# Fp4 rounding by half a step and a bit mask instead of a large addend

### Which function is being tuned?

```python
FP4_MAX, FP8_MAX = 6.0, 448.0
_FP4_VALS = [0.0, 0.5, 1.0, 1.5, 2.0, 3.0, 4.0, 6.0]
_FP4_MIDS = [0.25, 0.75, 1.25, 1.75, 2.5, 3.5, 5.0]

def fake_quant_nvfp4(x, global_scale):
    xb = x.reshape(..., 16)                                  # blocks of 16
    amax = max(abs(xb), axis=-1, keepdims=True)
    sc = clip(amax / FP4_MAX * global_scale, 0.0, FP8_MAX)
    sc8 = sc.astype(float8_e4m3fn).astype(float32)
    dq = sc8 / global_scale
    a = clip(abs(xb) / where(dq == 0, 1, dq), 0.0, FP4_MAX)
    q = sign(xb) * _FP4_VALS[digitize(a, _FP4_MIDS)]         # the step that the change rewrites
    return q * dq

def nvfp4_linear(x, w, s_in):
    s_w = FP8_MAX * FP4_MAX / max(abs(w))
    return fake_quant_nvfp4(x, s_in) @ fake_quant_nvfp4(w, s_w).T

hidden = silu(nvfp4_linear(x, gate_w, s_in)) * nvfp4_linear(x, up_w, s_in)   # 1024 wide
x = x + nvfp4_linear(hidden, down_w, s_in_down)
```

### Which lines change?

The values are scaled into a range in which the fp4 code stands in the upper bits of a float32 word. ScalarE reads the upper 16 bit halves of the words as int16 (every second 16 bit element), adds 32, which is half a step, and writes packed int16. VectorE takes these two at a time as int32 and masks them by a bitwise and: 1024 words for 2048 values. The clip and the multiply stay, with powers of two moved into constants. The order of the calls changes with it. Scaling becomes an instruction with two multiplications.

```diff
-        q_magic = level1[...][:, 0:T * D // 2].bitcast(BF16)
+        q_high = q_val.bitcast(I16).rearrange("p (n h) -> p n h", h=2)[:, :, 1]
+        q_step = level1[...][:, 0:T * D // 2].bitcast(I16)
...
-            def magnitude(i, part):
+            def half_step(i, part):
                 act.wait_ge(scaled_ready, i + 1)
-                act.activation(q_magic[:, part], q_val[:, part], ACT.Abs, scale=FP4_MAGIC).then_inc(magic_ready, 1)
+                act.activation(q_step[:, part], q_high[:, part], ACT.Identity, bias=HALF_STEP).then_inc(stepped, 1)
...
             def scale_to_fp4(src, rcp, part=ALL_OF_Q):
-                dve.tensor_tensor(q_val[:, part]..., src..., rcp..., ALU.mult).then_inc(scaled_ready, 1)
-            def add_magic(i, part=ALL_OF_Q):
-                dve.wait_ge(magic_ready, i + 1)
-                step(dve.scalar_tensor_tensor(out=q_val[:, part], in0=q_magic[:, part], scalar=FP4_MAGIC,
-                                              in1=q_val[:, part], op0=ALU.max, op1=ALU.add))
-            def take_magic(part=ALL_OF_Q):
-                step(dve.scalar_tensor_tensor(out=q_bf16[:, part], in0=q_magic[:, part], scalar=FP4_MAGIC,
-                                              in1=q_val[:, part], op0=ALU.max, op1=ALU.subtract, reverse1=True))
+                dve.scalar_tensor_tensor(out=q_val[:, part]..., in0=src..., scalar=HALF_WAY, in1=rcp...,
+                    op0=ALU.mult, op1=ALU.mult).then_inc(scaled_ready, 1)
+            def cut_to_code(i, part=ALL_OF_Q):
+                dve.wait_ge(stepped, i + 1)
+                step(dve.tensor_scalar(q_bf16[:, part].bitcast(I32), q_step[:, part].bitcast(I32), TWO_CODES, None,
+                                       ALU.bitwise_and))
...
@@ the loop over the chunks @@
-                add_magic(5 + 2 * c, tile[0])
+                cut_to_code(5 + 2 * c, tile[0])
+                cut_to_code(5 + 2 * c + 1, tile[1])
                 if more:
-                    add_magic(5 + 2 * c + 1, tile[1])
                     hidden(4 * c + 6)
                     settle()
-                    take_magic()
+                    clip_q()
                     hidden(4 * c + 7)
+                    settle()
+                    times_fp8(5 + c, hid_fp4, hid_fp4_ready, tile[0])
+                    times_fp8(5 + c, hid_fp4, hid_fp4_ready, tile[1])
                     chunk_max(c + 1)
                     settle()
-                    clip_q()
                     limit_blocks(1)
                     settle()
-                    times_fp8(5 + c, hid_fp4, hid_fp4_ready, tile[0])
                     magic_of_blocks(blk_scale[:, :], blk_magic[:, :])
                     settle()
-                    times_fp8(5 + c, hid_fp4, hid_fp4_ready, tile[1])
                     finish_blocks(1)
```

More of the change, by code:

```diff
@@ L22 @@
 I32 = mybir.dt.int32
+I16 = mybir.dt.int16
 ALU = mybir.AluOpType
@@ L45 @@
 NEARLY_ONE = 1.0 - 2.0 ** -21
-FP4_MAGIC = 1.1 * 2.0 ** 22
+HALF_WAY = 2.0 ** -63
+FP4_UNIT = 2.0 ** -126
+FP8_UNIT = 2.0 ** 118
+UNITS_LEFT = 2.0 ** 16
+HALF_STEP = 32.0
+TWO_CODES = 0xFFC0FFC0 - 2 ** 32
 FP8_MAGIC, FP8_LEAST = 0.99 * 2.0 ** 20, 1.2 * 2.0 ** 14
@@ L165, in perceiver_layer @@
         q_val = sorted4[:, :, :, :].rearrange("p t s c -> p (t s c)")[:, 0:T * D]
-        q_magic = level1[:, :, :, :].rearrange("p t s c -> p (t s c)")[:, 0:T * D // 2].bitcast(BF16)
+        q_high = q_val.bitcast(I16).rearrange("p (n h) -> p n h", h=2)[:, :, 1]
+        q_step = level1[:, :, :, :].rearrange("p t s c -> p (t s c)")[:, 0:T * D // 2].bitcast(I16)
         q_bf16 = low8[:, :, :, :].rearrange("p t s c -> p (t s c)")[:, 0:T * D // 2].bitcast(BF16)
@@ L253, in perceiver_layer @@
         fp8_spread = sem("fp8_spread")
-        magic_ready = sem("magic_ready")
+        stepped = sem("stepped")
         hid_done = sem("hid_done")
@@ L562, in spread_fp8 @@
                 act.activation(dst.rearrange("p (b j) -> p b j", j=16),
-                               fp8.rearrange("p (b o) -> p b o", o=1).broadcast_to([P, fp8.shape[1], 16]), ACT.Copy)\
+                               fp8.rearrange("p (b o) -> p b o", o=1).broadcast_to([P, fp8.shape[1], 16]), ACT.Copy,
+                               scale=FP8_UNIT)\
                     .then_inc(fp8_spread, 1)
@@ L584, in _ @@
             sums_to_sbuf(BATCH - 1)
-            magnitude(0, slice(0, T * D))
+            half_step(0, slice(0, T * D))
             def mixed_to_sbuf(m):
@@ L603, in _ @@
             xhat2_quad(1)
-            magnitude(1, slice(0, T * D))
+            half_step(1, slice(0, T * D))
             rstd_guess(2)
@@ L623, in _ @@
                     if t == 2:
-                        magnitude(2, slice(0, T * D))
+                        half_step(2, slice(0, T * D))
             act.preload_act_table_set(NAT_LOG_EXP)
@@ L665, in _ @@
             spread_fp8(3, x_fp4[:, 0:T * D // 2], blk_fp8[:, 0:P // 2])
-            magnitude(3, slice(0, T * D // 2))
+            half_step(3, slice(0, T * D // 2))
             normalise(4, x_hat3)
             spread_fp8(4, x_fp4[:, T * D // 2:T * D], blk_fp8[:, P // 2:P])
-            magnitude(4, slice(T * D // 2, T * D))
+            half_step(4, slice(T * D // 2, T * D))
             rows_oct(0)
@@ L679, in _ @@
                 for u in range(2):
-                    magnitude(5 + 2 * c + u, slice(u * HIDDEN, (u + 1) * HIDDEN))
+                    half_step(5 + 2 * c + u, slice(u * HIDDEN, (u + 1) * HIDDEN))
                 if more:
@@ L1039, in finish_blocks @@
                 round_fp8(blk_scale[:, part], blk_magic[:, part], blk_fp8[:, part])
-                then(dve.tensor_scalar(blk_rcp[:, part], blk_fp8[:, part], in_undo[:, which:which + 1], TINY,
+                then(dve.tensor_scalar(blk_rcp[:, part], blk_fp8[:, part], in_undo[:, which:which + 1], TINY / HALF_WAY,
                                        ALU.mult, ALU.max))
@@ L1045, in scale_to_fp4 @@
             def scale_to_fp4(src, rcp, part=ALL_OF_Q):
[L1047 to L1050, removed]
-            def add_magic(i, part=ALL_OF_Q):
-                dve.wait_ge(magic_ready, i + 1)
-                step(dve.scalar_tensor_tensor(out=q_val[:, part], in0=q_magic[:, part], scalar=FP4_MAGIC,
-                                              in1=q_val[:, part], op0=ALU.max, op1=ALU.add))
-            def take_magic(part=ALL_OF_Q):
-                step(dve.scalar_tensor_tensor(out=q_bf16[:, part], in0=q_magic[:, part], scalar=FP4_MAGIC,
-                                              in1=q_val[:, part], op0=ALU.max, op1=ALU.subtract, reverse1=True))
+                dve.scalar_tensor_tensor(
+                    out=q_val[:, part].rearrange("p (b j) -> p b j", j=16), in0=src.rearrange("p (b j) -> p b j", j=16),
+                    scalar=HALF_WAY, in1=rcp.rearrange("p (b o) -> p b o", o=1).broadcast_to([P, rcp.shape[1], 16]),
+                    op0=ALU.mult, op1=ALU.mult).then_inc(scaled_ready, 1)
[3 more added lines that the diff above has]
+                                       ALU.bitwise_and))
             def clip_q(part=ALL_OF_Q):
-                step(dve.tensor_scalar(q_bf16[:, part], q_bf16[:, part], FP4_MAX, -FP4_MAX, ALU.min, ALU.max))
+                step(dve.tensor_scalar(q_bf16[:, part], q_bf16[:, part], FP4_MAX * FP4_UNIT, -FP4_MAX * FP4_UNIT,
+                                       ALU.min, ALU.max))
             def times_fp8(i, dst, finished, part=ALL_OF_Q):
@@ L1214, in _ @@
             settle()
-            step(dve.tensor_scalar(in_undo[:, :], in_scale_inv[:, :], NEARLY_ONE, None, ALU.mult))
+            step(dve.tensor_scalar(in_undo[:, :], in_scale_inv[:, :], NEARLY_ONE / HALF_WAY, None, ALU.mult))
             def key_values(b):
@@ L1249, in _ @@
             then(dve.reciprocal(w_scale_inv[:, :], w_scale[:, :]))
-            step(dve.tensor_scalar(w_undo[:, :], w_scale_inv[:, :], NEARLY_ONE, None, ALU.mult))
-            step(dve.tensor_scalar(out_scale[:, 0:2], w_scale_inv[:, 0:2], in_scale_inv[:, 0:1], None, ALU.mult))
-            then(dve.tensor_scalar(out_scale[:, 2:3], w_scale_inv[:, 2:3], in_scale_inv[:, 1:2], None, ALU.mult))
+            step(dve.tensor_scalar(w_undo[:, :], w_scale_inv[:, :], NEARLY_ONE / HALF_WAY, None, ALU.mult))
+            step(dve.tensor_scalar(out_scale[:, 0:2], w_scale_inv[:, 0:2], in_scale_inv[:, 0:1], UNITS_LEFT,
+                                   ALU.mult, ALU.mult))
+            then(dve.tensor_scalar(out_scale[:, 2:3], w_scale_inv[:, 2:3], in_scale_inv[:, 1:2], UNITS_LEFT,
+                                   ALU.mult, ALU.mult))
             each = lambda a: a[:, :].rearrange("p (w o) -> p w o", o=1).broadcast_to([P, 3, P])
@@ L1264, in _ @@
             then(dve.tensor_tensor(w_rcp[:, :, :], w_fp8[:, :, :], each(w_undo), ALU.mult))
-            then(dve.tensor_scalar(w_rcp[:, :, :], w_rcp[:, :, :], TINY, None, ALU.max))
+            then(dve.tensor_scalar(w_rcp[:, :, :], w_rcp[:, :, :], TINY / HALF_WAY, None, ALU.max))
```

(50 more changed lines are left out.)

### What does the profiler show before the change?

The page is one execution under the profiler, slowest core; times in us unless marked ns, Lnnn a source line. Parts: engine busy times, 40 slices in busy tenths (PEclk is TensorE's granted clock), DMA queues, the critical chain, the costliest instruction groups (busy, mean ns, idle before and its releaser), DMA issues.

```text
span 529.8 us, 6014 instructions
## 1 busy us (share of the span) xinstructions
PE 402.4 (76%) x1877; PEld 309.4 (58%) x1880; DVE 481.7 (91%) x779; ACT 358.1 (68%) x943; POOL 15.8 (3%) x32
## 2 busy tenths in 40 slices
PE   2987749999988988888898857499899962455534
PEld 2876638887776876777687746388644431122322
DVE  5698989999999999999999999997986775999994
ACT  2479598998987798798789866655362475535541
POOL 3002500000000000000000000000000000000000
PEclk9998779999999999999999997699899995877766
DMA  7932002112211220221121120210000000000000
GB/s 244 364 108 79 0 2 74 45 42 80 80 40 41 79 72 10 79 81 38 43 79 47 35 79 4 77 79 2 0 0 1 1 1 1 0 0 20 21 19 21
DMA packets 27102, 27.65 MB, mean 52 GB/s; under 512 B 1216, under 2 KB 26816, under 8 KB 27072
## 3 DMA queue, kind: packets, MB, share of 16 engines
q1 hardware_dynamic: 26704, 27.27, 15.7%
q0 software_dynamic: 224, 0.01, 0.0%
q10 hardware_dynamic: 144, 0.00, 0.0%
HBM read 26.22 MB, written 1.05 MB: 51 GB/s over the span
## 4 chain that ended last, share of the span: by engine, by line
DVE 66%; PE 22%; ACT 8%; issue 2%; DMA 1%; SPq 0%; ACTq 0%
DVE focus_words L1121 6%; DVE focus_words L1107 6%; DVE mask L1179 6%; PE bank L876 6%; PE bank L730 5%; PE bank L794 3%; DVE merge L1155 3%; DVE level L1130 3%; DVE sorted L1137 3%; DVE sorted L1138 3%; DVE level L1131 3%; DVE sorted L1055 3%; DVE low L1060 3%; PE bank L702 2%; DVE amax L1016 2%
## 5 line engine op out<-in xcount | busy, mean ns | idle before, releaser
L794 PE MATMUL bank<-ctx_words,focus_words 128*128 128x257 f32 x512 | 120.3, 395 | 32.8 <-ACT focus_words L491 32.8
L730 PE MATMUL bank<-WkT,rows_T 128*128 128x256 f32 x512 | 125.7, 396 | 24.1 <-ACT rows_T L402 24.1
L794 PEld LDWEIGHTS bank<-ctx_words,focus_words 128*128 128x128 f32 x512 | 99.6, 197 | 50.9 <-ACT focus_words L491 36.3
L730 PEld LDWEIGHTS bank<-WkT,rows_T 128*128 128x128 f32 x512 | 98.5, 198 | 40.8 <-ACT rows_T L402 28.2
L480 ACT ACTIVATE focus_words<-focus_words,shift,ff 128x256 f32<-128x256 f32 x136 | 79.7, 588 | 0.6
L491 ACT ACTIVATE focus_words<-focus_words,row_scale 128x256 f32<-128x256 f32 x136 | 56.2, 503 | 32.5 <-DVE row_scale L1123 32.5
L402 ACT ACTIVATE rows_T<-bank 128x512 f32<-128x512 f32 x76 | 42.2, 599 | 22.8 <-PE bank L702 22.8
L447 ACT ACTIVATE focus_words<-bank 128x256 f32<-128x256 f32 x136 | 50.2, 384 | 6.8 <-PE bank L730 5.6
L1107 DVE SCALAR_TENSOR_TENSOR focus_words<-focus_words,key_and,key_xor 128x2048 int32<-128x2048 int32 x17 | 39.9, 2345 | 2.5 <-ACT focus_words L447 2.5
L1179 DVE TENSOR_TENSOR mask<-focus_words,fifth 128x2048 bf16<-128x2048 f32 x17 | 38.8, 2285 | 0.1
L1121 DVE TENSOR_TENSOR focus_words<-focus_words,mask 128x2048 f32<-128x2048 f32 x17 | 38.1, 2242 | 0.0
(11 more groups left out here) (182 smaller groups left out, 673.1 us busy)
## 6 DMA issues: line engine op xcount, KB each, us to landing
ctx_words<-in_ctx_dram SPq DMA_DIRECT2D x32, 512.0 KB, 3.7
ctx_words<-in_L_ffn_gate_w_dram SPq DMA_DIRECT2D x2, 1024.0 KB, 7.6
ctx_words<-in_L_ffn_up_w_dram SPq DMA_DIRECT2D x2, 1024.0 KB, 8.6
xs<-in_x_dram SPq DMA_DIRECT2D x4, 256.0 KB, 5.0
ctx_words<-in_L_ffn_down_w_dram SPq DMA_DIRECT2D x2, 512.0 KB, 9.5
ctx_words<-in_L_ffn_down_w_dram SPq DMA_DIRECT2D x1, 1024.0 KB, 4.6
out_dram<-xs SPq DMA_DIRECT2D x4, 256.0 KB, 2.2
focus_words<-in_L_attn_W_qkv_dram SPq DMA_DIRECT2D x1, 768.0 KB, 8.3
```

Of the source, the lines that this page charges most:

```text
L730: ins = pe.matmul(proj_bank[m][:, t * D:(t + 1) * D], rows_T[:, m % 2, 2 * t + k, :], WT[:, k, :], start=(k == 0), stop=(k == KT - 1))
L794: ins = pe.matmul(sum_bank[k][:, 0:GW], expo[slot][:, t, k * P:(k + 1) * P], ctx_ring[:, s, t, :], start=(s == 0 and t == 0), stop=(s == P ...
```

### What were the times without the change?

| what | value |
|---|---|
| profiled execution | 531.53 us, span 529.8 us |
| busy over the span: TensorE, VectorE, ScalarE | 76%, 91%, 68% |
| 366.5 to 379.5 us, end of the attention: VectorE busy, TensorE busy | 12.62 of 13.0, 10.39 |
| 379.5 to 426.7 us, projection and running sum | VectorE 36.39 of 47.2, TensorE 46.95 |
| 426.7 to 461.6 us, weights transposed, rows quantized, first hidden rows | VectorE 26.58 of 34.9 |
| 461.6 to 511.4 us, chunks 0 to 2 | VectorE 48.97 of 49.8, TensorE 24.37, ScalarE 22.51 |
| 511.4 to 529.8 us, chunk 3 and the end | VectorE 10.73 of 18.4 |
| last multiply by the fp8 scale, then last addition to x | starts 521.22 us, starts 526.46 us |
| granted TensorE clock in the five stretches (the third joined from two) | 1.00, 0.96, 0.83 and 0.78, 0.71, 0.67 |

### Faster or slower?

Change in run time: -3.5%.

The changed kernel takes 512.0 us (510.97 to 512.8) against 528.91 us before, ratio 0.9651 with an interval of 0.9616 to 0.9686: 16.9 us faster, where 20.2 us were forecast. Timed again in another comparison it took 511.18 us against 531.73 us, ratio 0.9621 (0.959 to 0.9651). That is 20.55 us. So up to 4 us of a difference of two times can come from ahead of the change, and the traces are compared from M on.

What follows compares the result with a forecast made beforehand. VectorE was taken to bound the kernel where most of the change acts. Savings of 10.5, 4.5, 2.4 and 2.8 us summed to 20.2 us, giving 508.8 us; the prediction was 509.0 us, between 505.5 and 512.5.

Steps and rivals of the forecast that it cites:

- The mask's price: VectorE's int32 mask over 1024 words: about 0.5 ns an element, 0.7 us, or 0.84 us as two halves.
- a mask at the rate of the additions: Int32 mask on VectorE: about 0.5 us more at each tile on the path, some 3 us, 512 us; no chance given.
- ScalarE's step: ScalarE's step on each half: same element count, so it keeps 1052 ns and runs beside other VectorE work.
- the feared slow reading of strided 16 bit halves: ScalarE at say 4 us a half: about 6 us more a chunk, near 533 us; slower overall given 0.02.
- The chunks: Chunks 0 to 2: VectorE work shrinks 3.8 us each, 3.5 taken since hidden rows may wait for silu; 10.5 us.
- The last chunk: Chunk 3: the last multiply ends near 6 us after the chunk's start instead of 10.5; 4.5 us.
- The rows in two halves: Rows before the chunks: additions lie on the path, but ScalarE's copies, table load and gate matmuls take over; 2.4 us.
- The attention's end: Where TensorE waits 2.25 us for VectorE: two passes shrink 1.6 us each until TensorE's own work binds; 2.8 us.
- The other two weights: Weights under TensorE's stretch from 379.5 to 426.7 us: nothing gained.

### Why was the prediction right, and where its sum was too large?

**The main cause.** The kernel is faster because VectorE no longer makes two passes of about 2.3 us each over every 2048 values, and makes one mask of 0.69 us (0.75 us in two halves) in their place, in stages where VectorE sets the pace. With two passes put back at the rows and the hidden chunks alone, in the changed kernel's own order of calls, it took 530.35 us against 531.49 us for the kernel before, ratio 0.9978 (0.9954 to 1.0003); the masks stay in there and make some 3.8 us of it. With the new arithmetic in the old order of calls it took 513.32 us against 531.49, ratio 0.9657, the whole gain. The measured gain is 16.9 us (528.91 to 512.0), and 20.55 us in a second comparison (531.73 to 511.18).

**The mask's price.** The forecast was 0.7 us for 1024 words, taken from the growth of float32 instructions with a constant; it measured 0.686 us, and 0.75 us as two halves where 0.84 were forecast. The rival, a mask at the rate of the additions (512 us in total), is out, although the total came to that figure for another reason. ScalarE's step was forecast at 1052 ns a half and took 1056 ns, so the feared slow reading of strided 16 bit halves, which would have made the kernel slower, isn't there.

**The chunks: the term that was mis-sized.** The forecast took 3.5 us off each of chunks 0 to 2, 10.5 us, leaving 0.3 us for hidden rows that wait for silu. The traces show 1.94, 2.67 and 2.68 us, 7.3 us together: the price of those waits is the term that was too small. The VectorE work did shrink by 3.9 us a chunk, but VectorE now waits for silu 1.79 us in chunk 0 and 1.08 us in chunks 1 and 2. In chunk 1 the gate and up matmuls that feed silu ran at a granted clock of 0.50 (1.2 GHz), 1.03 to 1.06 us a pair, after TensorE had sat idle 3.91 us; in the kernel before the first six pairs ran at 1.00 (2.4 GHz), about 0.60 us each, 1.09 us after the down matmuls. In chunk 0 they were slow in both kernels, after 6.97 and 6.98 us idle; there VectorE's longer list had covered it, and no longer does. Filling the idle time ahead of them with matmuls whose result nobody reads brought the clock to 1.00, the chunks to 12.9 us (14.2 us without, 16.2 to 16.8 us before) and the kernel to 510.04 us where the kernel before took 531.49 us. So 3.87 us of the chunks' gain was taken back by TensorE's clock in this profile. A second profile of the changed kernel had 2.6 us of such waits and not 4.0, and 1.2 us more gain in chunks 1 and 2. The Trainium skill, TensorE: Matmul & The Clock Gate, "HAM oscillation — how this bites in real kernels", describes a kernel whose matmul bursts start slow each time because TensorE waits between them. The granted clock in chunks 1 and 2 of the first profile agrees, 0.50 over the first pairs; in the second profile the first pair of chunk 1 still took 0.61 us after 4.30 us idle, and the slow ones came behind it.

**The last chunk.** Forecast 4.5 us, from an earlier last multiply by the fp8 scale; measured 3.97 us. The last multiply ends 5.79 us after the chunk's start and not 10.51, 4.7 us less. But both halves now reach TensorE together, while before the first half had been transposed and copied ahead, so from the last multiply to the last addition it takes 5.30 us and not 4.55.

**The rows in two halves.** Forecast 2.4 us, measured 2.58 us. VectorE waits 4.70 us for the first silu in both kernels, behind ScalarE's copies and table load and the gate matmuls, so these did take over as the forecast said. But in the old order of calls the new arithmetic took only 1.77 us off this stretch; the other 0.81 us came with the order, which the forecast didn't count. That the figure came out is in part luck.

**The attention's end.** From the second pair of mixed rows to the first projection matmul 2.8 us were forecast, two passes of VectorE shorter by 1.6 us each until TensorE binds. 3.31 us were measured, but this mechanism gave only 1.62 us of them: VectorE's list did get 3.2 us shorter ahead of the last mixed rows, but it then waited 0.43, 0.73 and 0.25 us for TensorE. The other 1.69 us were luck: sixteen output projection matmuls ran in 3.62 us and not in 5.30 (granted clock 1.00, against 0.71 over the 5.8 us that hold them before). A second profile of the kernel before showed the 5.30 us again. With both passes put back at the three weights this stretch took 19.31 us, against 16.61 without and 19.92 before, and its matmuls stayed fast; what tips the clock there stays open.

**The other two weights.** They lie under TensorE's projection stretch, which took 43.19 us in both kernels: nothing gained, as forecast.

**The sum.** 20.2 us were forecast and 17.15 us stand between the two traces, 18.7 us with the second profile of each kernel, and 16.9 us between the medians. The time of 512.0 us lies in the range of 505.5 to 512.5 us but at its upper end. Of the traces' 3.05 us too little, the chunks make 3.2 us and the last chunk 0.5 us, and 0.7 us too much at the attention's end and the rows stand against them. The times hold up to 4 us from ahead of the change besides, so that 512.0 us missed 509.0 by just the clock's 3 us is partly chance.

### What carries over to other kernels?

Where an engine sets the pace, replace passes over wide values by one-source passes over packed words: two instructions of 2.28 us became one of 0.69 us. Then ask what the shorter stage does to the engine that feeds it. Here the down matmuls moved away from the gate matmuls (3.91 us idle between them, 1.09 us before) and the clock dropped, and where it had been low before, VectorE no longer had the work to cover it: of the 11.8 us that VectorE had saved in three chunks, 4.0 us in one profile and 2.6 us in the other turned into waits. When a chain of waits has matmuls in it, read their duration per pair and the granted clock in that window, and look where the order of calls puts the neighbouring matmuls.

### What did the runs show of the hardware?

- An int32 bitwise and with a constant, SBUF to SBUF, takes 420 ns for 512 words and 686 ns for 1024, 0.52 ns a word, where each of the two two-source instructions that it replaces takes 2283 ns for 2048 values.
- ScalarE adding a constant to strided int16 halves with int16 output costs the same as float32 to bf16: 1056 ns and 1052 ns for 1024 elements.
- TensorE's clock after a pause isn't told by the pause alone: 0.71 over the next 5.8 us after 2.25 us idle (the same in two profiles), 1.00 after 2.86 us. A burst can also start fast and slow down: after 4.30 us idle the first pair of matmuls took 0.61 us and the next ones 0.87 and 1.06 us. The same chunks of the same kernel took 14.16 us in one profile and 13.5 us in another.
- Matmuls that only fill time kept the clock at 1.00 and made the chunks of a kernel shorter: 12.9 us in place of 14.2 us.
